# Edge sums of a graph layer in four parts of slots, three of them made between the later scatter chunks

**Trace summary.** The page is one execution under the profiler, slowest core; times in us unless marked ns, Lnnn a source line. Parts: engine busy times, 40 slices in busy tenths (PEclk is TensorE's granted clock), DMA queues, the critical chain, the costliest instruction groups (busy, mean ns, idle before and its releaser), DMA issues.

```text
span 1239.2 us, 22847 instructions
## 1 busy us (share of the span) xinstructions
PE 744.1 (60%) x7026; PEld 614.2 (50%) x7027; DVE 634.0 (51%) x1674; ACT 420.1 (34%) x981; POOL 502.3 (41%) x538
## 2 busy tenths in 40 slices
PE   2655733223323232320178999999987029999996
PEld 1444422112212121210156888888876029999895
DVE  6788655436636463533199888888852301111111
ACT  2223321212122222210034666666665014444331
POOL 0177777777777777778301100001010431111111
PEclk9996765656766565665599999999999569999999
DMA  8775722142212121209963333333181231111110
GB/s 324 282 225 175 216 78 69 50 116 82 70 48 70 50 70 48 69 29 208 168 135 79 71 75 73 73 73 68 35 263 44 111 136 51 45 49 54 52 51 18
DMA packets 130190, 124.08 MB, mean 100 GB/s; under 512 B 55071, under 2 KB 102389, under 8 KB 129879
## 3 DMA queue, kind: packets, MB, share of 16 engines
q1 hardware_dynamic: 90967, 76.95, 22.3%
q10 hardware_dynamic: 22464, 20.88, 7.0%
q0 software_dynamic: 16704, 25.54, 6.3%
HBM read 64.34 MB, written 59.61 MB: 100 GB/s over the span
## 4 chain that ended last, share of the span: by engine, by line
PE 42%; POOL 25%; issue 18%; DVE 6%; DMA 4%; ACT 3%; POOLq 1%; ACTq 1%; SPq 0%; DVEq 0%
POOL sorted_edges L502 24%; PE bank L967 16%; PE bank L1062 8%; PE bank L908 7%; PE bank L940 3%; PE bank L931 2%; PE bank L960 2%; PE bank L769 1%; DMA sorted_edges<-work 1%; PE bank L992 1%; ACT work L708 1%; DMA pair_table_parts<-arena 1%; DMA arena<-in_dst_row 1%; DVE arena L1221 1%; POOLq L502 1%
## 5 line engine op out<-in xcount | busy, mean ns | idle before, releaser
L502 POOL DMA_INDIRECT sorted_edges<-work x416 | 415.5, 999 | 183.0 <-issue 181.5
L804 PE MATMUL bank<-arena,identb 52*128 52x512 bf16 x104 | 49.9, 578 | 296.3 <-ACT arena L601 282.4
L967 PE MATMUL bank<-work,w_sb 128*128 128x128 f32 x1728 | 212.4, 279 | 4.9 <-ACT work L741 2.9
L967 PEld LDWEIGHTS bank<-work,w_sb 128*128 128x128 f32 x1728 | 202.7, 193 | 15.8 <-issue 10.9
L708 ACT ACTIVATE work<-bank,b1c 128x128 f32<-128x128 f32 x432 | 119.9, 377 | 122.0 <-PE bank L967 121.8
L804 PEld LDWEIGHTS bank<-arena,identb 52*128 (+1 forms) x104 | 6.6, 105 | 306.9 <-issue 248.3
L523 POOL TENSOR_SCALAR v<-mv 128x2 f32<-128x2 f32 x27 | 10.4, 387 | 309.3 <-DVE mv L1410 262.0
L908 PE MATMUL bank<-work,arena 128*64 128x144 f32 x1200 | 97.4, 300 | 63.9 <-DVE work L1354 59.8
L1354 DVE TENSOR_TENSOR work<-arena 128x864 f32<-128x864 f32 x100 | 105.8, 1058 | 27.5 <-PE bank L908 21.2
L618 ACT ACTIVATE work<-work 128x16 f32 (+1 forms) x52 | 8.8, 223 | 317.2 <-DMA sorted_edges<-work 309.6
L908 PEld LDWEIGHTS bank<-work,arena 128*64 128x64 f32 x1200 | 71.6, 139 | 83.1 <-issue 82.6
(11 more groups left out here) (187 smaller groups left out, 1176.2 us busy)
## 6 DMA issues: line engine op xcount, KB each, us to landing
sorted_edges<-arena SPq DMA_DIRECT2D x8, 1850.0 KB
arena<-sorted_edges SPq DMA_DIRECT2D x100, 148.0 KB, 2.4
arena<-in_edge_attr SPq DMA_DIRECT2D x26, 512.0 KB, 4.0
sorted_tokens<-zeros_m ACTq DMA_DIRECT2D x1, 8481.0 KB, 53.0
arena<-in_L_ffn_Wd SPq DMA_DIRECT2D x8, 1024.0 KB, 12.7
work<-sorted_tokens SPq DMA_DIRECT2D x29, 257.0 KB, 2.6
sorted_edges<-arena ACTq DMA_DIRECT2D x1, 7400.0 KB, 30.9
arena<-sorted_edges SPq DMA_DIRECT2D x100, 74.0 KB, 2.0
```

What stands on the lines that cost most here:

```text
L502: gp.indirect_dma_start(out=srt[:, :], out_offset=bass.IndirectOffsetOnAxis(ap=posi[par][:, c:c + 1], axis=0), in_=rec[par][:, c, :], in_o ...
L804: done = nc.tensor.matmul(ps[1 + k][:, :], identb[:, bass.ds(h, 1)].broadcast_to([NSUB, L]), reld[:, k * 512:(k + 1) * 512], start=True, s ...
L967: done = nc.tensor.matmul(out_[:, m * L:(m + 1) * L], w1_sb[:, k, (lo + m) * L:(lo + m + 1) * L], a[:, k, :], start=(k == 0), stop=(k == 1))
```

**Starting point.**

| | before |
|---|---|
| time, median of 3 | 1240.87 us (1239.06 to 1242.21) |
| the profiled execution | 1241.4 us, span 1239.2 us |
| PE (TensorE matmul) busy | 744.1 us, 60% |
| DVE (VectorE) busy | 634.0 us, 51% |
| POOL (GpSimd) busy | 502.3 us, 41% |
| ACT (ScalarE) busy | 420.1 us, 34% |
| chain that ended last | PE 42%, POOL 25%, issue 18%, DVE 6%, DMA 4%, ACT 3% |

**Task.**

```python
x = x + gnn(_layernorm(x), edge_attr_64, edge_weight1, edge_attr3_5x1, edge_attr3_3x1, ..., dst, src)
x = x + ffn(_layernorm(x)[None], ...)[0]

def gnn(x, rbf_r, factor_r, sph_v0, sph_v1, ..., j, i):
    _x = x @ W_down + b_down                               # 256 -> 64
    l0_pair = _x[j] * rbf_r * factor_r                     # one row of 64 per edge
    agg0 = segment_sum(l0_pair, i)
    agg1 = segment_sum(l0_pair[:, None, :] * sph_v1, i)    # 3 planes
    aggh = segment_sum(l0_pair[:, None, :] * sph_v0, i)    # 5 planes
    l0_node = _x * agg0 @ W_up0 + b_up0
    l1_node = sum(square(_x[:, None, :] * agg1 @ W_up1), axis=1)
    lh_node = sum(square(_x[:, None, :] * aggh @ W_uph), axis=1)
    node = concatenate([l0_node, l1_node, lh_node], axis=-1)
    h = silu(_layernorm(node @ W_n1 + b_n1, ln_g, ln_b))
    return h @ W_n2 + b_n2 + x

def ffn(x, ...):
    H = gelu(x @ W1 + b1)
    probs = softmax(H @ Wg + bg); assign = argmax(probs)
    return probs[assign] * (H @ Wd[assign] + bd[assign])
```

**Modification.**

- A bucket's slots come in four parts with fixed chunks: chunks 0 to 3 (80 rows for each bucket), 4 to 9 (112 rows), 10 to 17 (128), 18 to 25 (128). Rows of a tile of eight buckets are interleaved, so that one contiguous load brings all eight buckets of a tile.
- The sums of the first three parts (75 loads, one for each part and tile) are made between the chunks 12 to 25: VectorE makes the one-hots of eight slots, TensorE sums them, ScalarE copies the sums of the first two parts, VectorE adds those of the third.
- The node stage is left with the fourth part: one load, eight slots and eight sum matmuls for each tile, added by VectorE to what is there.
- Radial row, factor and the eight other factors of an edge come in one row of 73 values; before they were four inputs.
- The bias addition over all of `res` is made tile by tile between chunks 6 to 11; the order of input loads and zero fills is another, the first weights of the experts' layer are loaded after the 75 sums (their memory holds the slot ring), the check for full buckets is made once at the end instead of in every chunk, and hardware loops of the scatter and node stages are unrolled.

```diff
-FIRST = 8
-CAP1, CAP2 = L, 2 * L
+PART_CHUNKS = (4, 6, 8, 8)
+CAPS = (80, 112, L, L)
+PIECES = 4
+LATE = 12
+SUMS = [(p, t) for t in range(NT) for p in (0, 1)] + [(2, t) for t in range(NT)]
+DUE_AT = dict(zip(range(LATE, CHUNKS + 1), (0, 6, 12, 18, 24, 30, 36, 43, 50, 54, 58, 62, 66, 70, 75)))
+SL_RING = 3
-RING = 8
+RING = 3
...
 # SyncE
+            def load_slots(n):
+                part, t = SUMS[n]
+                if n >= SL_RING:
+                    sp.wait_ge(s["sl_ps"], n - SL_RING + 1)
+                slots_landed(sp, max(part, 1))
+                row = ROW_AT[part] + t * TB * CAPS[part]
+                sp.dma_start(sl_ring[n % SL_RING][0:CAPS[part], :, :].rearrange("p b r -> p (b r)"),
+                             srt[row:row + TB * CAPS[part], :].rearrange("(p b) r -> p (b r)", b=TB)).then_inc(ld_sl[n % SL_RING], 16)
...
 # GpSimd
-            with gp.Fori(0, FIRST // 2) as i:
-                scatter_chunk(i, 0)
-                scatter_chunk(i, 1)
...
+            for c in range(CHUNKS):
+                if c in PART_AT[1:]:
+                    gp.wait_ge(s["zfill2"], 16 * PIECES * PART_AT.index(c))
+                gp.wait_ge(s["gx_read"], 2 * c + 2)
+                gp.wait_ge(s["flds_v"], c + 1)
+                gp.wait_ge(s["flds_a"], c + 1)
+                gp.wait_ge(s["pos_ready"], c + 1)
+                for t in range(CHUNK):
+                    gp.indirect_dma_start(out=srt[:, :], out_offset=bass.IndirectOffsetOnAxis(ap=posi[:, c * CHUNK + t:c * CHUNK + t + 1], axis=0),
+                                          in_=rec[c % 2][:, t, :], in_offset=None, bounds_check=ROWS - 1,
+                                          oob_is_err=False).then_inc(scat[c % 2], 16)
...
 # TensorE
+            def slot_sums(n):
+                part, t = SUMS[n]
+                pe.wait_ge(ld_sl[n % SL_RING], 16 * (n // SL_RING) + 16)
+                pe.wait_ge(s["sl_ohs"], n + 1)
...
+                for q in range(4):
+                    for h in range(2):
+                        b = q + 4 * h
+                        done = nc.tensor.matmul(ps[3 + q // 2][h * P:(h + 1) * P, q % 2 * BW:(q % 2 + 1) * BW],
+                                                sl_ring[n % SL_RING][0:CAPS[part], b, 0:P],
+                                                sl_ohs[n % 2][0:CAPS[part], b, :, :].rearrange("p k w -> p (k w)"),
+                                                start=(part == 2 or part == 0 and q % 2 == 0), stop=True, skip_group_check=True)
+                done.then_inc(s["sl_ps"], 1)
...
+            for c in range(LATE, CHUNKS):
+                carry(c, 0)
+                ranks(c, 1)
+                carry(c, 1)
+                if c + 1 < CHUNKS:
+                    spread(2 * c + 2)
+                gather(2 * c)
+                gather(2 * c + 1)
+                if c + 1 < CHUNKS:
+                    spread(2 * c + 3)
+                    ranks(c + 1, 0)
+                for n in due(c):
+                    slot_sums(n)
...
-            def sums(i, j):
...
-                for c in range(SLOTS):
                     for h in range(2):
-                        done = nc.tensor.matmul(ps[0][h * P:(h + 1) * P, o * BW:(o + 1) * BW], ring[j][:, h, c, 0:P],
-                                                ohs[o][:, h * SLOTS + c, :, :].rearrange("p k w -> p (k w)"),
-                                                start=(c == 0), stop=(c == SLOTS - 1))
+            def sums(q):
+                def run(t, par):
...
+                        done = nc.tensor.matmul(ps[0][h * P:(h + 1) * P, q % 2 * BW:(q % 2 + 1) * BW], ring[t % RING][:, b, 0:P],
+                                                ohs[par][:, b, :, :].rearrange("p k w -> p (k w)"), start=True, stop=True)
...
 # VectorE
+            def hot_of(dst_, small, slots, rows):
+                first_ = (small[0:rows, :, :], slots[0:rows, :, R_LOC:R_LOC + 1].broadcast_to([rows, TB, W]),
+                          iota_w[0:rows, :].unsqueeze(1).broadcast_to([rows, TB, W]), ALU.is_equal)
+                second = (dst_[0:rows, :, :, :], small[0:rows, :, :].unsqueeze(2).broadcast_to([rows, TB, PLANES, W]),
+                          slots[0:rows, :, R_FAC:R_FAC + PLANES].unsqueeze(3).broadcast_to([rows, TB, PLANES, W]), ALU.mult)
+                return first_, second
+
+            def slot_hot(n):
+                one, nine = hot_of(sl_ohs[n % 2], sl_oh6[n % 2], sl_ring[n % SL_RING], CAPS[SUMS[n][0]])
...
+                dve.tensor_tensor(*one).then_inc(s["sl_oh"], 1)
...
+                dve.tensor_tensor(*nine).then_inc(s["sl_ohs"], 1)
+
+            def slot_add(n):
+                part, t = SUMS[n]
+                if part == 2:
...
+                    for k in range(2):
+                        row = agg[:, 4 * t + 2 * k:4 * t + 2 * k + 2, :, :].rearrange("p q s w -> p (q s w)")
+                        dve.tensor_tensor(row, row, ps[3 + k][:, 0:2 * BW], ALU.add).then_inc(s["sl_add"], 1)
...
+            for c in range(LATE, CHUNKS):
+                places(c)
+                rows_of(c)
+                for n in due(c):
+                    slot_hot(n)
+                    if n:
+                        slot_add(n - 1)
...
-            dve.tensor_tensor(res[:, :, :], res[:, :, :], bn2[:, :].unsqueeze(1).broadcast_to([L, NT, D]), ALU.add)
```

More of the change, by code:

```diff
@@ L39 @@
 R_FAC, R_LOC = P, P + PLANES
-FIRST = 8
-CAP1, CAP2 = L, 2 * L
-ROWS1 = NB * CAP1
-ROWS = ROWS1 + NB * CAP2
-PIECE = NB * CAP2 // FIRST
+PART_CHUNKS = (4, 6, 8, 8)
+CAPS = (80, 112, L, L)
+PARTS = len(CAPS)
+PART_AT = [sum(PART_CHUNKS[:p]) for p in range(PARTS + 1)]
+ROW_AT = [NB * sum(CAPS[:p]) for p in range(PARTS + 1)]
+ROWS = ROW_AT[-1]
+PIECES = 4
[3 more added lines that the diff above has]
+SL_RING = 3
 BASE_MAX = (NT - 1) * L
@@ L87, in gnn_moe @@
         res = recs[:, :, D:2 * D]
-        arena = sb("arena", [L, 20920])
+        arena = sb("arena", [L, ARENA])
         work = sb("work", [L, WORK])
[L92 to L102, removed]
@@ L123, in gnn_moe @@
[L123 to L133, removed]
+        where_at = 0
@@ new lines, in take, with take_work @@
+        def take(n):
+            nonlocal where_at
+            where_at += n
+            assert where_at <= ARENA
+            return arena[:, where_at - n:where_at]
+        def take_work(n):
+            nonlocal where_at
+            where_at += n
+            assert where_at <= WORK
+            return work[:, where_at - n:where_at]
+        agg = take(PAIRS * BW).rearrange("p (q s w) -> p q s w", s=PLANES, w=W)
+        at_sums = where_at
+        where_at = 0
+        tab = take(NT * P).rearrange("p (t c) -> p t c", c=P)
@@ new lines, in gnn_moe @@
+        tab3 = take(3 * NT * P // 2).bitcast(BF16).rearrange("p (t j c) -> p t j c", j=3, c=P)
+        rest = take(STEP * P).rearrange("p (t c) -> p t c", c=P)
+        xn = [take(D).rearrange("p (k d) -> p k d", k=2) for _ in range(2)]
+        xst = take(NT * 6).rearrange("p (t s) -> p t s", s=6)
+        dsts = take(SUB).bitcast(I32)[0:NSUB, :]
+        firsts = take(NSUB)[0:NSUB, :]
+        dup = take(TILES)
+        srci, dsti, tile_i, in_tile = (take(TILES).bitcast(I32) for _ in range(4))
@@ new lines, in gnn_moe @@
+        assert where_at <= at_sums
+        where_at = at_sums
+        onehot = take(2 * CHUNK * NKP // 2).bitcast(BF16).rearrange("p (t k) -> p t k", k=NKP)
+        rb = [take(CHUNK * FIELDS).rearrange("p (h t c) -> p h t c", h=2, c=FIELDS) for _ in range(2)]
+        reld = take(SUB // 2).bitcast(BF16)[0:NSUB, :]
+        away = [take(SUB // 2).bitcast(BF16) for _ in range(2)]
+        pick = [take(SUB // 2).bitcast(BF16).rearrange("p (t e) -> p t e", e=L) for _ in range(4)]
+        xwin = [take(3 * P // 2).bitcast(BF16).rearrange("p (j c) -> p j c", j=3) for _ in range(4)]
@@ new lines, in gnn_moe @@
+        pairf, val, inv, posb = (take(TILES) for _ in range(4))
+        shr = take(TILES).bitcast(I32)
+        xnt = hid.rearrange("p t (k n) -> p t k n", k=2)
+        sl_ohs = [hid[:, TB * n:TB * n + TB, 0:BW].rearrange("p b (k w) -> p b k w", w=W) for n in range(2)]
+        sl_oh6 = [hid[:, 2 * TB + n, 0:TB * W].rearrange("p (b w) -> p b w", w=W) for n in range(2)]
+        where_at = at_sums
+        ring = [take(TB * REC).rearrange("p (b r) -> p b r", r=REC) for _ in range(RING)]
+        oh6 = [take(TB * W).rearrange("p (b w) -> p b w", w=W) for _ in range(2)]
@@ L135, in gnn_moe @@
+        ohs = [take(TB * BW).rearrange("p (b k w) -> p b k w", k=PLANES, w=W) for _ in range(2)]
         wd_sb = arena[:, 0:NE * HID // L * D]
         bd_sb = arena[:, NE * HID // L * D:(NE * HID // L + NE) * D]
[L138 to L147, removed]
@@ L160, in gnn_moe @@
[L160 to L168, removed]
+        assert where_at >= (NE * HID // L + NE) * D
+        at_node = where_at
         nx = [take(4 * BW) for _ in range(2)]
         sq = [take(2 * 8 * 4 * W).rearrange("p (h s n) -> p h s n", h=2, s=8) for _ in range(2)]
-        at_node = at
```

(190 more changed lines are left out.)

507 lines of the change are left out of this document (216 added, 291 removed).

**Forecast.** It took GpSimd's indirect writes to bound the scatter stage and TensorE the node stage. 1241 - 65 (node stage) - 5 (bias split) + 53 (products) + 3 (smaller additions) = 1227 us, range 1188 to 1266.

**After the run.** New time over old: 1.0065, so slower.

The changed kernel takes 1250.5 us (median of 6 runs, 1246.2 to 1253.7), the kernel before 1242.2 us beside it: ratio 1.0065, 95% interval 1.0040 to 1.0091. It is 0.65% slower; 1227 us, faster than before, was forecast. That lies inside the stated range of 1188 to 1266 us but on the other side of the kernel before.

What follows compares the result with a forecast made beforehand.

Steps and rivals of the forecast that it cites:

- the price in the scatter stage: Scatter stage: 75 one-hot products with two SBUF operands each hold GpSimd's writes about 0.7 us, adding 53 us.
- smaller additions: Scatter stage: smaller VectorE additions beside the scatters add some 3 us.
- splitting the bias addition: Scatter stage: splitting the 6.86 us bias addition, beside which a write took 6.42 us, wins back about 5 us.
- VectorE's load fits: Scatter stage: VectorE's load per chunk, 12 us plus about 12, still fits into the 25 us a chunk then takes.
- the gain of the node stage: Node stage: 1000 of 1200 sum matmuls leave TensorE, 81 us, of which 65 us are booked as saved.
- discount for handovers: Node stage: only 65 of 81 us booked, as handovers between engines show once TensorE is no longer full.
- The strongest way to the other side: Scatter stage: products hold GpSimd 1.36 us each, slot loads make VectorE the longer chain; about 1270 us; slower overall 0.32.

**Why the prediction was wrong.**

**Main cause.** The move did shorten the node stage, by 35.7 us, but the 75 one-hot products that it brought beside the scatters read both operands from SBUF and held GpSimd's indirect writes, so the scatters ended 40.6 us later (641.0 us instead of 600.4), and the zero fill of 8.5 MB, which clears the array that the expert stage scatters tokens into, slid beside the last scatter and delayed the node stage's first loads by another 8.1 us. Together 48.7 us were paid for 35.7, and the result is 0.65% slower. With the products' small operand in PSUM the kernel took 1229.7 us, with the fill issued inside the node stage 1237.1 us, with both 1218.0 us, 2.0% below the kernel before.

**Right: the price in the scatter stage.** The prediction said that a VectorE operation with two SBUF operands holds GpSimd, at about 0.7 us for each product, plus 3 us from smaller additions and less 5 us won by splitting the bias addition: 51 us net. The writes' busy time grew by 41.1 us and GpSimd's idle time not at all. The long writes hold 46.7 us above the usual 0.98, which over 75 products is 0.62 us each, their small one-hots counted in. With one operand of the products in PSUM and all else alike the mean write went from 1098 to 1008 ns. The Trainium skill, page "SBUF — State Buffer", section "Who interferes with whom", says that a VectorE instruction with two SBUF inputs contends with a GpSimd instruction that reads SBUF, and one with at most one SBUF input does not. The trace agrees in both: 1.81 us for a write beside the first kind, 0.98 us beside the second. The same section infers that such a `tensor_tensor` leaves descriptor generation alone. These indirect writes, which also read their offsets from SBUF, were held all the same; in which of the two steps no run here shows.

**Right by luck: VectorE's load fits.** The prediction gave a chunk 25 us and VectorE 24 of them. That held only because the stalls stretched the chunk: with them gone, the last scatter came at 617.5 us and not near 600, with 14.6 us of GpSimd's idle time put down to VectorE's row products. So of the 40.6 us by which the scatter stage grew this edit gave back 23.5.

**Wrong: the gain of the node stage, booked as 65 of 81 us.** This is the step that failed. The prediction let 1000 of 1200 sum matmuls leave TensorE, 81 us at their mean of 81 ns, and booked 65 of it, the rest being a discount for handovers between engines. The stage became 35.7 us shorter. The prediction took the 1200 records of the sums for 1200 matmuls of the source, of which 200 stay. An fp32 matmul of this kernel leaves two records: 100 bucket pairs with six matmuls made the 1200, and the 25 tiles with eight make 400. And it priced them at the old 81 ns, though they now come in groups of four records between other work instead of twelve: 125 ns each. What stays is therefore 50.1 us and not 16, what leaves 47.3 and not 81: the count took 16 us of the gain and the price another 18. In two groups for each tile instead of four the same 400 records took 38.9 us instead of 50.4, so the length of the group sets most of their price.

The steady step of a tile went from 12.64 to 10.96 us, with TensorE at 98% and its granted clock at 1.00, full speed, as before. Over 25 tiles that is 42 us. With the fill out of the way the stage kept 39 of them (371.3 us from first one-hots to experts, 410.5 before), and with the fill beside its start 35.7. So the discount for handovers, 16 us in the forecast, was if anything too large. The 3 us between 42 and 39 are lost at the start of the stage, where the granted clock was 0.50 for the first 20 us instead of 0.83; how much of them is the clock no run here isolates.

**Missing: the zero fill.** The prediction's sum had no term for a transfer whose issue hangs on the order of ScalarE's program. ScalarE issued it at 556.4 us before and at 622.8 us after, as it now waits for the last of the 75 sums. It takes 51 us; the first record load took 9.9 us instead of 2.7. Issued in chunk 8 it freed these loads (2.8 us) but held the next transfers of ScalarE for 36 us, and that kernel took 1261.8 us. With the fill issued in the node stage's seventh step the gap between last scatter and first one-hots is 5.9 us, against 20.6, and even against 12.5 in the kernel before, where the last scatter's landing took 8.1 us instead of 2.2 with the same fill under way. The Trainium skill, page "DMA: Bandwidth & Descriptors", section "Issuing engines are not separate DMA queues", says that transfers started by different engines run on the same 16 DMA engines and interleave. The trace agrees: a load of SyncE's went from 2.8 to 9.9 us beside a fill of ScalarE's.

**The sum redone.** 1239 + 40.6 (scatters) + 8.1 (first loads) - 35.7 (node stage) = 1252, the span of the traced execution. The forecast was 14 us less than before and the traced span is 13 more: of the 27 us between them the node stage's missing gain makes 29 and the first loads 8, and the scatters, 10 us cheaper than booked, take 10 off. The strongest way to the other side that the prediction named, products that hold GpSimd for their full 1.36 us and slot loads as the longer chain, did not happen: the stalls were smaller than booked, and the miss came from the gain's side. At about 1270 us it also lay outside the prediction's own range, which ended at 1266.

**What to carry to other kernels.**

VectorE's work moved beside GpSimd's indirect writes is not free when its operations read two operands in SBUF: a small one-hot put into an idle PSUM bank won back 19 us here without changing any work. Nor is it free without that, once VectorE's own load fills the chunk: GpSimd then waited 14.6 us for it. Count records against source matmuls before pricing a matmul group, and price it by its new group length, not by its old mean. And when an engine's program gains a wait, list the transfers that it issues behind that wait: a fill that nobody needs for 300 us can land in front of the one load that everybody waits for, and put in front of the issuing engine's own small loads it blocks them (36 us here); inside a stage whose loads run three tiles ahead it cost nothing.

**What the runs showed of the hardware that was not expected.**

- A small transfer can be slow to issue behind a large one of the same engine: right behind the 8.5 MB fill, ScalarE's issue of a bias of 0.5 KB took 35.8 to 37.4 us in all three kernels with this order, and in the one read closely its compute stood still for 41 us.
- A held write ends 0.85 to 0.87 us after the end of the VectorE operation that holds it, wherever it began. That held for the 6.86 us addition, for the products and for the small one-hots. With one operand of the products in PSUM no long write ended so behind a product; the 11 over 1.2 us that were left (64 before the edit) ended so behind bias additions and small one-hots, which read two operands in SBUF.
- fp32 matmuls of 144 columns on half-width tiles cost TensorE, at a granted clock of 1.00 in the steady stretch, 81 ns a record in groups of twelve, 97 in groups of eight and 125 in groups of four.
